# The last group's convolution moved to TensorE, and its silus and gates to two earlier sessions

## The edit

The last group (group 3) no longer goes through projection, copy and taps. Its convolution is made by TensorE out of xnT in four products per block of 128 channels, each with projection weights that carry one tap's factor and with xnT shifted by that tap. The weights `wk` are made in the prologue: the projection weights are turned (three transposes, one copy), twelve diagonal matrices are made by ScalarE as the identity scaled by a tap, and three products `weigh_taps` and three copies give `wk`. The silus and gates of group 2 now stand at the end of pair 0, those of group 3 at the end of pair 1, in place of one session in pair 2. Banks, waits, turns and the store and load order of B and C follow.

```diff
+        wk = sb("wk", [P, NB, TAPS * P])
+        taps_diag = late[:, 0:NB * GW].rearrange("p (m n) -> p m n", m=NB)
+        winT = hT_last[:, :, :].rearrange("p b t -> p (b t)")[:, 0:NXBC]
 # banks
-            return (4 + p, 4 + p, 5 + p, 7 - 2 * p)[g]
+            return (4 + p, 4 + p, 5 + p, 5 + 2 * p)[g]
+        CONV_BANK = (7, 5, 6)
 # DMA queue: pair(i)
+                    if isinstance(i, int) and 1 <= i <= 2 and k == 0:
+                        ahead(2 * i, 0, sums=False)
+                        store_bc(1 + i)
+                        ahead(2 * i, 0, chunk=False)
 # ScalarE: silu_block(g, m)
+                if g == G - 1:
+                    act.wait_ge(conv_done, m + 1)
+                    act.activation(cv[:, m, :], bank[CONV_BANK[m]][:, :], ACT.Silu, bias=col(C_CONVB + m)).then_inc(cv_ready, 1)
 # ScalarE: prologue
+            act.wait_ge(consts, 3)
+            for m in range(NB):
+                for k in range(TAPS):
+                    act.activation(taps_diag[:, m, k * P:(k + 1) * P], ident[:, :], ACT.Copy, scale=col(C_CONVW + m * TAPS + k)).then_inc(diag_ready, 1)
+            act.wait_ge(win_turned, 1)
+            act.activation(winT, bank[3][:, 0:NXBC], ACT.Copy).then_inc(winT_ready, 1)
             act.wait_ge(zeroed, 1)
             take_xnT(0)
...
             first_tap(0, 2)
+            for m in range(NB):
+                act.wait_ge(wk_done, m + 1)
+                act.activation(wk[:, m, :], bank[4 + m][:, :], ACT.Copy).then_inc(wk_ready, 1)
             take_raw(1, 0)
...
-            take_raw(G - 1, 0)
             chunk_decay(1, 1, 0)
             scale_off(0, 0)
-            take_raw(G - 1, 1)
-            take_raw(G - 1, 2)
 # ScalarE: pair(i)
-                if isinstance(i, int) and i == 2:
-                    for m in range(NB):
-                        silu_block(2, m)
-                    gate_half(2, 0)
-                    gate_half(2, 1)
...
-                    gate_half(G - 1, 0)
-                    gate_half(G - 1, 1)
                     for j in range(GT):
-                        take_xs(2, j)
+                        take_xs(G - 1, j)
...
-                    first_tap(G - 1, 0)
...
-                if isinstance(i, int) and i == 2:
-                    for m in range(NB):
-                        silu_block(G - 1, m)
...
+                if isinstance(i, int) and i == 1:
+                    take_xs(2, 0)
...
-                    first_tap(G - 1, 1)
-                    first_tap(G - 1, 2)
...
+                if isinstance(i, int) and i < 2:
+                    for m in range(NB):
+                        silu_block(2 + i, m)
+                    gate_half(2 + i, 0)
+                    gate_half(2 + i, 1)
                 if begun(i):
                     ln2(i - 1)
 # TensorE
+            def convolve(m):
+                for k in range(TAPS):
+                    last = pe.matmul(bank[CONV_BANK[m]][:, :], wk[:, m, k * P:(k + 1) * P],
+                                     xnT[:, (G - 1) * GW - TAPS + 1 + k:G * GW - TAPS + 1 + k], start=(k == 0), stop=(k == TAPS - 1))
+                last.then_inc(conv_done, 1)
+            def weigh_taps(m):
+                pe.wait_ge(winT_ready, 1)
+                pe.wait_ge(diag_ready, (m + 1) * TAPS)
+                pe.matmul(bank[4 + m][:, :], winT[:, m * P:(m + 1) * P], taps_diag[:, m, :], start=True, stop=True).then_inc(wk_done, 1)
 # TensorE: prologue
+            for m in range(NB):
+                last = pe.transpose(bank[3][:, m * P:(m + 1) * P], win[:, DI + m * P:DI + (m + 1) * P], ident[:, :])
+            last.then_inc(win_turned, 1)
             turn_xn(0)
             xbc_proj(0, 0)
             turn_xn(1)
             xbc_proj(0, 1)
+            weigh_taps(0)
             turn_xn(2)
             xbc_proj(0, 2)
+            weigh_taps(1)
             turn_xn(3)
+            weigh_taps(2)
...
-            for m in range(NB):
-                xbc_proj(G - 1, m)
 # TensorE: pair(i), after diag(2 * i, 0)
                 if isinstance(i, int) and i == 1:
-                    z_half(2, 0)
-                    z_half(2, 1)
+                    pe.wait_ge(cv_ready, 3 * NB)
+                    pe.wait_ge(z_read, 3 * 2)
+                    turn_tile(2, 0)
+                    convolve(1)
+                    turn_tile(2, 1)
+                if isinstance(i, int) and i == 2:
                     z_half(G - 1, 0)
-                if isinstance(i, int) and i == 2:
                     z_half(G - 1, 1)
-                    pe.wait_ge(cv_ready, G * NB - NB)
...
+                    pe.wait_ge(cv_ready, G * NB)
+                    turn_tile(G - 1, 0)
                     pe.wait_ge(z_read, 2 * G)
+                    for j in range(1, GT):
+                        turn_tile(G - 1, j)
+                    pe.wait_ge(xs_ready, NT)
...
+                if isinstance(i, int) and i == 1:
+                    turn_tile(2, 2)
                 turn_yg(2 * i, 0)
                 diag(2 * i + 1, 1)
+                if isinstance(i, int) and i == 1:
+                    turn_tile(2, 3)
+                    pe.wait_ge(xs_ready, 3 * GT)
+                    convolve(2)
...
+                if isinstance(i, int) and i == 0:
+                    z_half(2, 0)
+                    z_half(2, 1)
+                    convolve(0)
                 project(2 * i, 0)
 # VectorE: pair(i)
-                if isinstance(i, int) and i < 2:
-                    for k in range(1, TAPS):
-                        tap(G - 1, 2 * i, k)
...
-                if isinstance(i, int) and i == 0:
-                    for k in range(1, TAPS):
-                        tap(G - 1, 1, k)
```

More of the change, by code:

```diff
@@ L210, in acc_of @@
                 return late[:, m * GW:(m + 1) * GW]
-            if g == G - 1:
-                return late[:, 2 * H * P:2 * H * P + GW] if m == NB - 1 else \
-                    hT_last[:, 2 * m:2 * m + 2, :].rearrange("p b t -> p (b t)")
             return acc[:, m, :]
@@ L228, in build @@
             sem("xx_ready"), sem("tap0_ready"))
+        diag_ready, win_turned, winT_ready, wk_done, wk_ready, conv_done = (
+            sem("diag_ready"), sem("win_turned"), sem("winT_ready"), sem("wk_done"), sem("wk_ready"), sem("conv_done"))
         xn_turned, xnT_ready, xbc_done, raw_ready = sem("xn_turned"), sem("xnT_ready"), sem("xbc_done"), sem("raw_ready")
@@ L285, in z_bank @@
         def z_bank(g, p):
-            return (4 + p, 4 + p, 5 + p, 7 - 2 * p)[g]
+            return (4 + p, 4 + p, 5 + p, 5 + 2 * p)[g]
         def xbc_bank(g, m):
-            return 1 + m if g < G - 1 else (4, 5, 3)[m]
+            return 1 + m
+        CONV_BANK = (7, 5, 6)
         def turned(g, j):
-            if g < G - 1:
-                return bank[6 + j % 2][:, 0:DI + N]
-            return bank[5 - j % 2][:, 0:DI + N]
+            return bank[6 if g == 2 else 6 + j % 2][:, 0:DI + N]
         block = ctx.enter_context(nc.Block())
@@ L365, in pair @@
                 for k in range(2):
-                    ahead(2 * i + k, k, chunk=not last, sums=not (last or late and k == 1))
+                    if isinstance(i, int) and 1 <= i <= 2 and k == 0:
+                        ahead(2 * i, 0, sums=False)
+                        store_bc(1 + i)
+                        ahead(2 * i, 0, chunk=False)
+                    else:
+                        ahead(2 * i + k, k, chunk=not last, sums=not (last or late and k == 1))
                     if k == 0 and begun(i - 2):
@@ L377, in _ @@
             pair(1)
-            store_bc(2)
             pair(2)
-            store_bc(G - 1)
             sp_q.wait_ge(bc_stored, 16 * G)
@@ L615, in silu_block @@
                     act.wait_ge(bc_stored, 16 * g)
-                act.wait_ge(tap_done, g * SC + TAP_COUNT[m] + TAPS_V[m])
-                act.activation(cv[:, m, :], acc_of(g, m), ACT.Silu, bias=col(C_CONVB + m)).then_inc(cv_ready, 1)
+                if g == G - 1:
+                    act.wait_ge(conv_done, m + 1)
+                    act.activation(cv[:, m, :], bank[CONV_BANK[m]][:, :], ACT.Silu, bias=col(C_CONVB + m)).then_inc(cv_ready, 1)
+                else:
+                    act.wait_ge(tap_done, g * SC + TAP_COUNT[m] + TAPS_V[m])
+                    act.activation(cv[:, m, :], acc_of(g, m), ACT.Silu, bias=col(C_CONVB + m)).then_inc(cv_ready, 1)
             def take_xs(g, j):
@@ L731, in hidden @@
                     act.wait_ge(ov_done, q)
-                else:
-                    act.wait_ge(cv_ready, G * NB)
                 act.activation(hT[:, b, :], bank[6 + b % 2][:, 0:2 * P], ACT.Relu, bias=col(C_OB1 + b)).then_inc(hid_ready, 1)
@@ L784, in pair @@
                     chunk_decay(2 * i + 2, 0, i + 1)
-                if isinstance(i, int) and i == 0:
-                    first_tap(G - 1, 1)
-                    first_tap(G - 1, 2)
+                if isinstance(i, int) and i == 1:
+                    take_xs(2, 1)
                 sum_squares(2 * i, 0)
```

(50 more changed lines are left out.)

## What the kernel has to compute

```python
xn = layernorm(layernorm(x)) * ln_w + ln_b
zxbcdt = xn @ in_proj_w.T
z, xBC, dt = zxbcdt[..., :256], zxbcdt[..., 256:640], zxbcdt[..., 640:]
xBC = silu(causal_depthwise_conv(xBC, conv_w, taps=4) + conv_b)   # 384 channels
xs, Bm, Cm = xBC[..., :256], xBC[..., 256:320], xBC[..., 320:384]
y = ssd(xs * dt, dt * A, Bm, Cm) + D_skip * xs                     # state carried along the tokens
yg = y * silu(z);  yg = yg * rsqrt(mean(yg ** 2) + eps) * norm_w
x1 = x + yg @ out_proj_w.T
# then layer norm, router, experts with 160 places each, an overflow path for tokens without a place
```

## Baseline

| | |
|---|---|
| time, median of 3 runs | 198.88 us (196.95 to 200.71) |
| the profiled execution: time, span | 199.21 us, 197.0 us |
| mean granted TensorE clock | 0.893 |
| TensorE busy | 160.5 us (81%), 907 matmuls |
| VectorE busy | 137.7 us (70%), 470 instructions |
| ScalarE busy | 120.0 us (61%), 340 instructions |
| GpSimd busy | 112.0 us (57%), 197 instructions |

### Profiler output for the unedited kernel

How to read it: one execution, slowest core, us unless ns; L and a number is a source line. 1 busy time by engine, 2 the same in 40 slices (tenths; PEclk the granted TensorE clock), 3 DMA queues, 4 the chain that set the end, 5 groups by cost and what they waited for, 6 DMA issues and landing times.

```text
span 197.0 us, 3750 instructions
## 1 busy us (share of the span) xinstructions
PE 160.5 (81%) x907; PEld 129.2 (66%) x907; DVE 137.7 (70%) x470; ACT 120.0 (61%) x340; POOL 112.0 (57%) x197
## 2 busy tenths in 40 slices
PE   0299969866997858998999898999989589999920
PEld 0248626344786644886988696978968369999810
DVE  2799999799999970357789898998987232644400
ACT  3156799979845394789587588676844611433300
POOL 2389600094555703036797989979795561047883
PEclk9999997899589755579999999999999957999995
DMA  5900401552624013025445354533040004213343
GB/s 115 312 9 2 125 9 63 106 154 88 178 76 154 11 62 84 0 44 169 133 109 168 87 162 105 180 120 105 23 125 30 9 12 116 74 15 32 29 39 27
DMA packets 19615, 17.05 MB, mean 87 GB/s; under 512 B 4061, under 2 KB 14443, under 8 KB 19600
## 3 DMA queue, kind: packets, MB, share of 16 engines
q1 hardware_dynamic: 17648, 15.56, 27.8%
q0 software_dynamic: 1952, 1.32, 4.9%
HBM read 12.24 MB, written 4.50 MB: 85 GB/s over the span
## 4 chain that ended last, share of the span: by engine, by line
PE 27%; POOL 21%; issue 16%; DVE 16%; ACT 12%; DMA 4%; POOLq 2%; DVEq 0%; SPq 0%; ACTq 0%
PE bank L1194 4%; POOL slots_dram L526 4%; PE bank L893 3%; PE bank L1208 3%; ACT cv L617 3%; DVE acc L1287 2%; POOL rs L506 2%; DVE state L1390 2%; PE bank L922 2%; POOL out_rows L577 2%; PE bank L1044 2%; POOL xw L478 2%; DVE hT_last L1287 2%; PE bank L874 2%; PE bank L881 2%
## 5 line engine op out<-in xcount | busy, mean ns | idle before, releaser
L478 POOL TENSOR_TENSOR xw<-xs_all,w_all 128x256 f32<-128x256 f32 (+1 forms) x16 | 12.1, 760 | 16.7 <-DVE w_all L1370 16.7
L675 ACT ACTIVATE late<-csb,ncs_all 128x128 f32<-128x128 f32 x64 | 20.5, 404 | 1.3 <-DMA csb<-cs_dram 1.2
L577 POOL DMA_INDIRECT out_rows<-raw,tok x10 | 15.6, 1555 | 9.5 <-ACT raw L847 6.8
L734 ACT ACTIVATE late<-bank,par 128x256 f32<-128x256 f32 x28 | 12.7, 473 | 13.5 <-PE bank L1044 13.5
L490 POOL TENSOR_TENSOR msq<-ssq,eps_sum 128x1 f32<-128x1 f32 x16 | 5.1, 320 | 27.3 <-ACT junk L695 27.2
L994 PE MATMUL bank<-xdt,m_t 128*128 128x64 f32 x128 | 18.6, 295 | 2.1 <-issue 1.8
L994 PEld LDWEIGHTS bank<-xdt,m_t 128*128 128x128 f32 x128 | 17.9, 215 | 3.5 <-issue 3.5
L526 POOL DMA_INDIRECT slots_dram<-rowS,sloti x14 | 14.5, 1033 | 6.0 <-issue 6.0
L1044 PE MATMUL bank<-xfT,wo 128*128 128x256 f32 x56 | 16.4, 417 | 0.1
L1075 PE MATMUL bank<-wo,late 128*128 128x128 f32 x112 | 16.1, 301 | 0.0
L893 PE MATMUL bank<-xnT,win 128*128 128x512 f32 x24 | 13.9, 692 | 2.1 <-ACT xnT L590 0.9
(11 more groups left out here) (174 smaller groups left out, 434.4 us busy)
## 6 DMA issues: line engine op xcount, KB each, us to landing
csb<-cs_dram SPq DMA_DIRECT2D x16, 256.0 KB, 3.5
w1s<-in_w SPq DMA_DIRECT2D x8, 256.0 KB, 3.5
w2s<-in_w SPq DMA_DIRECT2D x8, 256.0 KB, 3.9
x_all<-in_x SPq DMA_DIRECT2D x4, 256.0 KB, 5.4
bc_dram<-cv SPq DMA_DIRECT2D x4, 256.0 KB, 3.4
bcT<-bc_dram SPq DMA_DIRECT2D x16, 64.0 KB, 2.6
out_rows<-outrow SPq DMA_DIRECT2D x7, 128.0 KB, 1.9
slots_dram<-fill SPq DMA_DIRECT2D x1, 645.0 KB, 5.6
```

The costliest lines, as they stand in the source:

```text
L478: pool.tensor_tensor(by_head(xw[:, k, :], HD), by_head(xs_of(c), HD), heads(w_all[:, bass.ds(c * H, H)], HD), ALU.mult).then_inc(xw_ready, 1)
L577: pool.indirect_dma_start(out, bass.IndirectOffsetOnAxis(ap=tok[:, t:t + 1], axis=0), yrow[:, t, :], None, bounds_check=T - 1, oob_is_err= ...
L675: last = act.activation(decay[:, k, h * P:(h + 1) * P], csb[:, k, h * P:(h + 1) * P], ACT.Exp, bias=ncs_all[:, bass.ds(c * H + h, 1)])
```

## A guess before measuring

The prediction took VectorE to bound 39 to 66 us before, and TensorE to become the limit after. It summed 198.9 - 4.7 + 1.8 = 196, plus one microsecond for waits at the two sessions: 197.0 us, range 190 to 203.5.

## On the chip

Slower: a run takes 2.8% more time than it did.

| | before | changed |
|---|---|---|
| median | 198.87 us (10 runs, 196.4 to 201.3) | 203.82 us (10 runs, 201.7 to 206.1) |
| ratio | 1 | 1.028, 95% interval 1.021 to 1.035: slower |
| profiled execution: time, span | 199.21 us, 197.0 us | 201.80 us, 199.8 us |
| mean granted TensorE clock | 0.893 | 0.907 |

The profiled execution of the changed kernel is at the fast end of its runs: the traces explain 2.8 us of span, the medians differ by 5.0 us.

The account below looks back on a forecast made before the run.

Parts of the forecast that it names:

- TensorE becomes the limit: From 46 to 98 us: VectorE sheds about 6.7 us of taps, but TensorE then limits, so only 4.7 us are won.
- The size of the products: Twelve convolution products on TensorE, by three products in 2.81 us, were to cost 11.2 us.
- It needs 47.3 us, where 52 stand now: 4.7 us won: From 46 to 98 us: TensorE's 44.1 us of clock-scaled work, at the loop's busy share, needs 47.3 us, winning 4.7.
- The rival that was named: TensorE idles at the sessions, half clock for 15 us slows convolution products: some 7.5 us more, 204 us; slower overall: 0.20.
- The prologue's net cost of 1.8 us: Before the scan: weigh_taps lengthens TensorE's chain, the last group's removed work gives some back; net cost about 1.8 us.
- The three products that weigh the taps: In the prologue: three products put into TensorE's unbroken chain from 9.5 to 21 us, 2.8 us.
- a gift: In the prologue: the last group's copies and three products, gone, give back perhaps 1 us.
- slack beside them: Sessions of silus and gates: ScalarE's one more pair of table loads, 2 x 1.28 us, falls where there is slack.
- The loop and the experts stay: The steady loop and the experts after the opening of the scan were to keep their time, with no term in the sum.

## Looking back

### Why the prediction was wrong

**The main cause of the measured outcome.** The last group's convolution costs more on TensorE than its taps did on VectorE. Measured by ratio to the kernel before: the two sessions alone make it faster, 0.986; the making of the weighted weights adds 0.009 to 0.012 (1.7 us and 2.4 us, measured with and without the products); the twelve products add 0.030 to 0.033 (5.9 and 6.6 us). Together 1.028. Taking nine of the twelve products out, with the weights not made, brought the ratio from 1.020 to 0.990. In the traces the opening of the scan, from the first product of chunk 0 to that of chunk 7, takes 52.9 us with twelve products and 47.8 with three, at nearly the same granted clock (0.83 and 0.82).

**"TensorE becomes the limit": right.** In the changed kernel it is busy for 20.00 of the 20 us from 46 to 66 us, and VectorE for 14.02, which had 19.63 before. The size of the products was right as well: 11.0 us for the twelve, forecast 11.2.

**"It needs 47.3 us, where 52 stand now: 4.7 us won": this step failed.** These are TensorE's work and the time it needs from 46 to 98 us. The forecast scaled the work to whole clock (32.9 us), added the products (44.1), and divided by the busy share of the loop, which runs at whole clock. So it put the half clock of this stretch at nothing, and counted what the kernel before loses to it (44.2 us busy for 32.9 of work, 11.3 us) as a saving. By the same measure the changed kernel's work from 46 to 98 us is 20.00 x 0.81 + 15.57 x 1.00 + 13.76 x 0.76 = 42.2 us, even less than the forecast 44.1. But the three stretches have 49.3 us of busy time: 7.1 us go to half clock, and 2.7 us are idle, which makes up the 52 us. In the old pair 2 the half clock went away (18 us at 0.51 became 1.00); it stands from 40 to 53.5 us and from 84 to 91 us instead. From the scan's first product of chunk 0 to that of chunk 7 the changed kernel takes 52.9 us, the kernel before 52.8: nothing is won there, and this is 4.7 of the 6.8 us between the forecast 197.0 and the median 203.8. The profiled execution took 201.8 us; the other 2.0 us to the median are in no trace at hand.

**The rival that was named.** It said that TensorE is again granted half clock for some 15 us, worth 7.5 us, and gave 204 us, half a microsecond outside the range that the prediction stated. The loss to half clock has the size measured, 7.1 us. That the total agrees with 203.8 us is luck in part: 2.0 us of the median are not in the trace. Place and reason were not as said: the products themselves ran at whole clock (3.6 to 3.7 us per four), and the first spell in the scan began at 39.9 us, at the end of the prologue, after an idle time of 1.87 us and as one of 1.98 began, not at a session. The Trainium skill's page "TensorE: Matmul & The Clock Gate", Part 1, says that half rate is the default state and activity lifts it. The idle times at this spell's start fit that. Filling them with four unread products put whole clock there, but half clock came from 50 to 57 us instead and the time rose to 208.7 us. And in the kernel with one product per block the clock fell at 20.2 us, with no idle time of TensorE's from 9.4 us on. A spell's place is thus not something to bank on in a sum.

**The prologue's net cost of 1.8 us: about right.** The trace has 1.1 us at the scan's first product; the runs give 1.7 to 2.4 us. The three products that weigh the taps took 3.06 us, 2.8 forecast, but TensorE's chain grew by less: its second projection took 1.14 us in place of 1.91. It may be that TensorE's earlier start with the turns of the weights, at 6.6 us, brought this; no run tests it. What the forecast called a gift, the last group's three projections taken out, also took away the work that filled TensorE's last 3 us before the scan.

**The sessions with "slack beside them": right in sign.** Alone they win 2.7 us. The one additional pair of table loads is there, 1.28 us each. The Trainium skill's page "ScalarE: Activation LUTs", section "What ACT_TABLE_LOAD costs", gives 1283 ns for the load, and the trace agrees. In the second session ScalarE also waits 2.76 us for the gate's products, which stand behind TensorE's queue of other work:

```profile
72.33 1.28 ACT L625 ACT_TABLE_LOAD   x1
73.63 2.06 ACT L625 ACTIVATE cv<-bank,par 128x512 f32<-128x512 f32 x3
78.45 0.60 ACT L613 ACTIVATE sz_all<-bank 128x512 f32<-128x512 f32 x1 [2.76 <-PE bank L927]
```

**"The loop and the experts stay": off by 1.1 us in the loop, and by 0.6 us behind it.** GpSimd, busy for 39.7 of the 46 us from 98 to 144 us, was set going 4.5 us later by ScalarE's sum of squares, TensorE's first product of chunk 8 waited for it, and the loop could not make that up.

What stays open: the medians differ by 5.0 us and the two profiles by 2.8 us of span, so a part of the loss isn't in the trace at hand. With one product per block but the weights made, the ratio was 1.020 (1.009 to 1.031), against 0.990 without the making; the making was worth only 0.009 to 0.012 elsewhere. So with the weights made, leaving nine products out brought back only 0.008. In the two profiles the opening of the scan is equal, 47.8 us; the kernel that makes the weights begins it 3.5 us later, and about 2.4 us of that is a spell of half clock in the prologue that the changed kernel, with the same code up to there, does not have. Whether that spell comes in most executions, and what the rest of the gap is, four runs don't say. How the loss of 0.030 to 0.033 divides over the twelve products is therefore open; its sum is measured both with and without the making.

### What to carry to other kernels

When work moves from one engine to another, compare it with what the receiving engine has free in that very stretch: VectorE's 6.7 us of taps became 11 us of products on an engine with 3.9 us idle there (16.14 busy of 20). Half clock in the old profile is not a reserve to be counted on whole: in the opening of the scan the kernel before had a granted clock of 0.74 over 52.8 us, some 27 us of half clock, and of these some 18 stood again in the changed kernel (0.83 over 52.9 us), at other places. A change with two parts is best measured in its parts: here the sessions of silus and gates alone were 1.4% faster, and the convolution hid it.

### What the runs showed that was not expected

Half clock comes in spells, in these traces of 3 to 20 us, whose place moves with the work. Between 40 and 100 us they stand at 49 to 56 and 66 to 86 us before, at 40 to 53.5 and 84 to 91 us with the change, and at 50 to 57 and 84 to 91 us with fillers; all three have one more at about 32 to 36 us, and others behind the loop. Most of them begin in or shortly after an idle time of TensorE's, but not all. In the kernel with one product per block the clock falls at 20.2 us, while TensorE's row of these 12 us shows no idle time:

```profile
18.00:30.00 12.00, 12.00 (x49) 8.51 (x48) 7.15 (x26) 7.46 (x14) 4.64 (x12) 0.72 0.20 55
```

In the changed kernel the same products at the same place ran at a granted clock of 1.00, and nothing here shows why. The kernel with one product per block and no making has such a spell there too, from 20.3 to 23.4 us. Mean granted clock and time do not go together across kernels: 0.893 and 199.2 us before, 0.907 and 201.8 us changed, 0.910 and 208.8 us with fillers.

At the start of the trace the clock row reads 1.00 while durations are those of half clock. In the changed kernel, TensorE:

```profile
9.54 2.07 PE L897 MATMUL bank<-xnT,win 128*128 128x512 f32 x2 [0.93 <-ACT xnT L597]
...
12.26 1.14 PE L897 MATMUL bank<-xnT,win 128*128 128x512 f32 x2
```

The same product takes 2.07 and then 1.14 us, both in slices of granted clock 9 or more. For comparison, three such products in one block took 2.82 us at whole clock (0.94 each), and 5.07 us (1.69 each) where another profile has 0.50. So at the start of the trace the durations, not the row, tell the clock.
